# A splat and wavelet kernel: one exponent table and one ratio per axis for the kernel profiles, some products on GpSimd, the queues of the first tile in another order

**Profile.** The page is one execution under the profiler, slowest core; times in us unless marked ns, Lnnn a source line. Parts: engine busy times, 40 slices in busy tenths (PEclk is TensorE's granted clock), DMA queues, the critical chain, the costliest instruction groups (busy, mean ns, idle before and its releaser), DMA issues.

```text
span 233.5 us, 3447 instructions
## 1 busy us (share of the span) xinstructions
PE 199.6 (85%) x1329; PEld 127.2 (54%) x1329; DVE 187.7 (80%) x233; ACT 121.0 (52%) x231; POOL 123.5 (53%) x82
## 2 busy tenths in 40 slices
PE   0104888889999999999899995999996999999991
PEld 0003676558878988878544452444553445544450
DVE  1797988897299966999999999399999997625384
ACT  2436997620887639312599832772248422632231
POOL 0667999950910054000039994519996099993000
PEclk9999999999999999999999998899999999999999
DMA  7999600000006080000000599996522888249767
GB/s 186 229 245 215 141 3 0 0 3 11 4 8 206 8 192 8 0 0 3 0 1 3 79 218 248 215 222 128 121 51 52 203 152 152 51 104 211 190 182 177
DMA packets 12036, 24.62 MB, mean 105 GB/s; under 512 B 5602, under 2 KB 6644, under 8 KB 10996
## 3 DMA queue, kind: packets, MB, share of 16 engines
q1 hardware_dynamic: 8612, 19.18, 36.6%
q10 hardware_dynamic: 3408, 5.22, 9.8%
HBM read 6.11 MB, written 4.72 MB: 46 GB/s over the span
## 4 chain that ended last, share of the span: by engine, by line
PE 51%; DVE 25%; POOL 8%; ACT 8%; DMA 4%; SPq 2%; issue 1%; ACTq 0%; DVEq 0%
PE psum L949 25%; PE psum L1018 20%; DVE psum L1180 18%; POOL kt L545 7%; DMA x_sb<-in_x_dram 4%; PE psum L914 3%; ACT kt L774 2%; DVE xt_u L1203 2%; ACT psum L746 2%; SPq L435 1%; DVE small L1056 1%; DVE x_sb L1101 1%; ACT kt L673 1%; ACT xh_t L690 1%; PE psum L975 1%
## 5 line engine op out<-in xcount | busy, mean ns | idle before, releaser
L1018 PE MATMUL psum<-xt_u,cv_t 128*128 128x480 f16 (+1 forms) x540 | 106.3, 360 | 5.8 <-ACT xt_u L757 3.9
L1018 PEld LDWEIGHTS psum<-xt_u,cv_t 128*128 128x128 f16 x540 | 53.0, 99 | 58.5 <-issue 5.4
L949 PE MATMUL psum<-kt,xt_u 128*128 128x280 f16 (+14 forms) x648 | 76.2, 274 | 3.3 <-POOL kt L545 3.1
L949 PEld LDWEIGHTS psum<-kt,xt_u 128*128 128x128 f16 x648 | 59.0, 99 | 18.4 <-POOL kt L545 3.5
L1180 DVE SCALAR_TENSOR_TENSOR psum<-xh_t,dwc,psum 128x768 f32<-128x768 f32 (+1 forms) x36 | 64.7, 1820 | 4.4 <-ACT psum L746 3.7
L774 ACT ACTIVATE kt<-psum,small 128x10 f32<-128x10 f32 (+7 forms) x84 | 30.2, 447 | 41.2 <-PE psum L1018 40.5
L701 ACT ACTIVATE r_sb<-psum,small 128x480 f32<-128x480 f32 (+1 forms) x20 | 12.0, 636 | 27.4 <-PE psum L949 27.4
L1180 DVE SCALAR_TENSOR_TENSOR acc<-xh_t,dwc,acc 128x768 f32<-128x768 f32 (+1 forms) x12 | 21.7, 1838 | 3.2 <-ACT acc L746 2.9
L381 POOL TENSOR_TENSOR r_sb<-x_sb 128x1152 f32<-128x1152 f32 x2 | 5.3, 2637 | 30.4 <-DVE x_sb L1101 30.4
L593 POOL TENSOR_TENSOR hp<-kt 128x1152 f32<-128x1152 f32 x3 | 9.1, 3021 | 14.0 <-DMA kt<-kt 13.9
L914 PE MATMUL psum<-cst,xh_t 128*128 128x128 f32 x72 | 12.6, 301 | 4.3 <-DVE xh_t L1296 2.8
(11 more groups left out here) (133 smaller groups left out, 213.1 us busy)
## 6 DMA issues: line engine op xcount, KB each, us to landing
ht<-hp SPq DMA_DIRECT2D x15, 288.0 KB, 5.5
kt<-kt ACTq DMA_DIRECT2D x12, 288.0 KB, 5.0
r_sb<-x_sb SPq DMA_DIRECT2D x12, 288.0 KB, 6.9
out_dram<-r_sb SPq DMA_DIRECT2D x12, 288.0 KB, 4.5
x_sb<-in_x_dram SPq DMA_DIRECT2D x4, 576.0 KB, 13.9
x_sb<-in_x_dram SPq DMA_DIRECT2D x4, 288.0 KB, 6.0
x_sb<-in_x_dram SPq DMA_DIRECT2D x4, 192.0 KB, 7.7
cvw<-in_L_conv_cv_w_dram SPq DMA_DIRECT2D x1, 576.0 KB, 16.4
```

The source lines that it names most:

```text
L949: last = pe.matmul(o[:, lo - r0:hi - r0, c0:c1], xt[:, xs, t % 2, n, :], src[:, lo - ROWS[a][0]:hi - ROWS[a][0], :], start=(first and (xs, ...
L1018: last = pe.matmul(o[:, h0 - r0:h1 - r0, c0:c1], cv_t[:, ws, t, :], u[:, b % 2, us, h0 + dr:h1 + dr, c0 + dc:c1 + dc], start=(t == TAP_ORD ...
```

**Starting point.**

| | before |
|---|---|
| median of 3 runs | 235.65 us (235.36 to 235.77) |
| the profiled execution: its time, its span | 235.25 us, 233.5 us |
| mean granted clock of TensorE | 0.992 of full speed |
| busy: TensorE, VectorE, GpSimd, ScalarE | 199.6, 187.7, 123.5, 121.0 us |
| chain that ended last, by engine | TensorE 51%, VectorE 25%, GpSimd 8%, ScalarE 8%, DMA 4% |
| GpSimd's remainders, line 545 | 10 of 1.500 us and 8 of 1.715 us mean |
| table of constants read first | 492.5 KB |

**Task.**

```python
x = x + splat(group_norm(x), sigma_x, sigma_y, opacity)
x = x + wavelet_conv(group_norm(x), ...)          # Haar, 3x3 depthwise, 1x1, 3x3, GELU, inverse Haar

def splat(inp, sigma_x, sigma_y, opacity):
    ax = linspace(-5, 5, 21)
    z = -0.5 * (ax[i] ** 2 / sigma_x ** 2 + ax[j] ** 2 / sigma_y ** 2)
    kernel = exp(z) / (2 * pi * sigma_x * sigma_y)
    kernel = kernel / kernel.max(axis=(1, 2))             # one 21 x 21 table per pixel
    kt = bilinear_translate(pad(kernel, 48, 48), tx, ty)  # (1 - f) * g[n] + f * g[n + 1] on either axis
    out = einsum('bpc,phw->bchw', colors * opacity, kt)
    return clip(out, 0, 1)
```

**Change tried.** The bilinear weights leave the tables: each axis has one table of exponents (with a very negative one outside the Gaussian), and a profile is `e[n] + ratio * e[n + 1]` by one operation for a block; the two factors (1 - f) are multiplied into the opacity. The axis profiles, GpSimd's before on the column axis, are made by VectorE; GpSimd makes the products of chunks 1 to 3 and, ahead of the first normalisation, the remainders of chunks 0 and 1, with that of chunk 2 between its scale and its pixels. VectorE makes product 0 ahead of the moments, and the remainders of chunks 11, 15 and 17. The scale of the normalisation comes from one power, with the factor 256 folded into the variance. The high parts 0 and 1 on ScalarE stand in the first pixels' statistics, and the turns, high parts and remainders of tiles 0 and 1 in another order. The table of constants has 449 columns instead of 985.

```diff
+NEVER = -1e34
+
+
 def profile_tables(blocks, width, start, pixel):
 
     first = (PATCH - K) // 2
-    arg = np.zeros((P, blocks, width + 1), np.float32)
-    w0 = np.zeros((P, blocks, width), np.float32)
-    w1 = np.zeros((P, blocks, width), np.float32)
+    arg = np.full((P, blocks, width + 1), NEVER, np.float32)
+    part = np.zeros((P, blocks), np.float64)
     for p in range(P):
         for k in range(blocks):
+            part[p, k] = shift(pixel(p, k)) - np.floor(shift(pixel(p, k)))
             for h in range(width + 1):
-                y = start[k] + h + shift(pixel(p, k))
-                n = int(np.floor(y)) - first
+                n = int(np.floor(start[k] + h + shift(pixel(p, k)))) - first
                 if 0 <= n < K:
                     arg[p, k, h] = -0.5 * (-5.0 + 10.0 * n / (K - 1)) ** 2
-                if h < width:
-                    w0[p, k, h] = (1 - (y - np.floor(y))) * (0 <= n < K)
-                    w1[p, k, h] = (y - np.floor(y)) * (0 <= n + 1 < K)
-    return [t.reshape(P, -1) for t in (arg, w0, w1)]
+    return arg.reshape(P, -1), part
...
+    argy, party = profile_tables(NA, NRW, [r[0] for r in ROWS], lambda p, a: RB * a + p // CB)
+    argx, partx = profile_tables(NJ, NCW, [c[0] for c in COLS], lambda p, j: CB * j + p % CB)
+    both = ((1 - partx)[:, :, None] * (1 - party)[:, None, :]).reshape(P, CH)
     parts = [np.eye(P, dtype=np.float32)]
-    parts += profile_tables(NA, NRW, [r[0] for r in ROWS], lambda p, a: RB * a + p // CB)
-    parts += profile_tables(NJ, NCW, [c[0] for c in COLS], lambda p, j: CB * j + p % CB)
-    parts += [(-2.0 / PIX * (k == 0)).astype(np.float32)[:, None], np.full((P, 1), -0.5, np.float32)]
+    parts += [(-2.0 / PIX * (k == 0))[:, None], np.full((P, 1), -0.5), np.full((P, 1), GN_EPS / XS ** 2)]
+    parts += [argy, argx, party / (1 - party), partx / (1 - partx), both]
     parts += [inverse.reshape(P, P), edge_table()]
-    return np.ascontiguousarray(np.concatenate(parts, axis=1))
-
-
-CONST_W = P + NA * (3 * NRW + 1) + NJ * (3 * NCW + 1) + 2
+    return np.ascontiguousarray(np.concatenate([t.astype(np.float32) for t in parts], axis=1))
+
+
+TABLES = P + 3
+CONST_W = TABLES + NA * (NRW + 1) + NJ * (NCW + 1) + NA + NJ + CH
+LATER = GR * PATCH + 2 * P + 1 + EDGE_W
+POOL_PRODUCTS = 4
...
+        pool_rows = sb("pool_rows", [P, POOL_PRODUCTS, NRW])
...
-        ty = prof[:, PT:PT + CH * NRW].rearrange("p (j a h) -> p j a h", j=NJ, a=NA)
-        tx = prof[:, PT + CH * NRW:PT + CH * (NRW + NCW)].rearrange("p (j a w) -> p j a w", j=NJ, a=NA)
...
-        ey = psum[:, 2 * 512:2 * 512 + EY].rearrange("p (j a h) -> p j a h", j=NJ, a=NA)
-        gy = psum[:, 4 * 512:4 * 512 + CH * NRW].rearrange("p (j a h) -> p j a h", j=NJ, a=NA)
+        ey = prof[:, 0:EY].rearrange("p (j a h) -> p j a h", j=NJ, a=NA)
...
-        FIRST_TURNS = {1: 3, 4: 4}
-        NEXT_TURNS = [{5: 0, 6: 1, 7: 2, 10: 3, 11: 4}, {12: 0, 13: 1, 14: 2, 16: 3, 17: 4},
+        FIRST_TURNS = {0: 3, 6: 4}
+        NEXT_TURNS = [{6: 0, 8: 1, 9: 2, 12: 3, 13: 4}, {12: 0, 13: 1, 14: 2, 16: 3, 17: 4},
...
-        HI_AFTER = {0: [(0, 0)], 1: [(0, 1)], 2: [(0, 2)], 4: [(0, 3)], 6: [(0, 4)],
-                    11: [(1, 0)], 12: [(1, 1)], 13: [(1, 2)], 15: [(1, 3)], 16: [(1, 4)]}
-        LO_AFTER = {2: [(0, 0)], 3: [(0, 1)], 4: [(0, 2)], 6: [(0, 3)], 8: [(0, 4)],
-                    12: [(1, 0)], 13: [(1, 1)], 14: [(1, 2)], 16: [(1, 3)], 17: [(1, 4)]}
-        RIGHT_AFTER = 6
+        HI_AFTER = {4: [(0, 2)], 5: [(0, 3)], 9: [(0, 4), (1, 0)], 13: [(1, 1)], 14: [(1, 2)],
+                    16: [(1, 3)], 17: [(1, 4)]}
+        LO_AFTER = {4: [(0, 0), (0, 1)], 7: [(0, 2), (0, 3)], 12: [(0, 4), (1, 0)], 15: [(1, 1)]}
+        RIGHT_AFTER = 7
         POOL_RESULTS = 2
+        VECTOR_LO = (11, 15, 17)
...
-            sp.wait_ge(gx_done, 1)
...
-                rstd, scale, bias = (gn1[:, 8 * q + n:8 * q + n + 1] for n in range(3))
-                mean, var, negm = (gn1[:, 8 * q + n:8 * q + n + 1] for n in (3, 4, 7))
+                scale, bias = (gn1[:, 8 * q + n:8 * q + n + 1] for n in (1, 2))
+                mean, var = (gn1[:, 8 * q + n:8 * q + n + 1] for n in (3, 4))
                 pool.wait_ge(var1, q + 1)
-                link(pool.tensor_tensor(rstd, var, mhalf, ALU.pow))
-                pool.tensor_scalar(scale, rstd, XS, None, ALU.mult)
-                pool.tensor_scalar(bias, mean, rstd, -XS, ALU.mult, ALU.mult).then_inc(scale1, 1)
+                pool.tensor_tensor(scale, var, mhalf, ALU.pow).then_inc(scale1, 1)
                 pool.wait_ge(scale1, q + 1)
+                pool.tensor_scalar(bias, mean, scale, -1.0, ALU.mult, ALU.mult).then_inc(bias1, 1)
                 if q:
                     pool.wait_ge(tr_done, TB)
+                else:
+                    kernel_lo(2)
+                pool.wait_ge(bias1, q + 1)
                 out_, in_ = norm_tile(q, 0, *((0, HALF) if q else (2 * NORM, 3 * NORM)))
                 pool.tensor_scalar(out_, in_, scale, bias, ALU.mult, ALU.add).then_inc(xh_pool, 1)
+
+            def mean_columns(q):
+
+                mean, negm = (gn1[:, 8 * q + n:8 * q + n + 1] for n in (3, 7))
                 pool.tensor_scalar(negm, mean, -1.0, None, ALU.mult)
                 pool.tensor_scalar(mom[:, MOM * q + MOM - 1:MOM * (q + 1)], mean, 0.5, None,
                                    ALU.mult).then_inc(negm_done, 1)
+
+            def kernel(n):
+
+                a, j = n // NJ, n % NJ
+                nr, nc_ = ROWS[a][1] - ROWS[a][0], COLS[j][1] - COLS[j][0]
+                dst = slot(n).rearrange("p (r c) -> p r c", c=nc_)
+                pool.tensor_tensor(dst, pool_rows[:, n, 0:nr].unsqueeze(2).to_broadcast([P, nr, nc_]),
+                                   gx[:, j, a, 0:nc_].unsqueeze(1).to_broadcast([P, nr, nc_]),
+                                   ALU.mult).then_inc(prod_pool, 1)
...
-            pool.wait_ge(ex_done, 1)
-            link(pool.tensor_tensor(tx, ex[:, :, :, 0:NCW], by_col(wx0, NCW), ALU.mult))
-            link(pool.tensor_tensor(gx, ex[:, :, :, 1:NCW + 1], by_col(wx1, NCW), ALU.mult))
-            link(pool.tensor_tensor(gx, gx, tx, ALU.add))
-            pool.wait_ge(opn_done, 1)
-            pool.tensor_tensor(gx, gx, each(ov, NCW), ALU.mult).then_inc(gx_done, 1)
+            for b in range(PB):
+                own, other = (ident[:, 64 * b + 32 * n:64 * b + 32 * (n + 1)].unsqueeze(2).to_broadcast([P, 32, 4])
+                              for n in range(2))
+                pool.tensor_tensor(spread[:, P * b:P * (b + 1)].rearrange("p (c k) -> p c k", k=4), own, other,
+                                   ALU.add).then_inc(spread_done, 1)
+            pool.wait_ge(prod_rows, 1)
+            pool.wait_ge(gx_done, 1)
+            kernel(1)
+            kernel(2)
+            kernel_lo(0)
+            kernel(3)
+            kernel_lo(1)
             normalise(0)
-            for n in range(CH):
-                kernel_lo(n)
+            for n in range(3, CH):
+                if n not in VECTOR_LO:
+                    kernel_lo(n)
+            mean_columns(0)
             pool.wait_ge(x_in[2], 32 * PB)
             normalise(1)
+            mean_columns(1)
...
+                kernel_hi(0)
+                kernel_hi(1)
...
-            first_pixels()
-
             def kernel_hi(n):
-                act.wait_ge(prod_done, n + 1)
+                if 0 < n < POOL_PRODUCTS:
+                    act.wait_ge(prod_pool, n)
+                else:
+                    act.wait_ge(prod_done, n - POOL_PRODUCTS + 2 if n else 1)
                 act.activation(kt[:, 0, KOFF[n]:KOFF[n + 1]], slot(n), ACT.Copy).then_inc(kt_hi_done, 1)
...
-                act.wait_ge(scale1, q + 1)
+                act.wait_ge(bias1, q + 1)
...
-            for n in range(CH):
+            first_pixels()
+            kernel_hi(2)
+            kernel_hi(3)
+            normalise(0, 0)
+            pixels_hi(0, 0)
+            pixels_hi(0, 1)
+            for n in range(POOL_PRODUCTS, CH):
                 kernel_hi(n)
-                if n == 0:
-                    normalise(0, 0)
                 if n == RIGHT_AFTER:
...
-                if t == 0:
-                    pe.wait_ge(kt_lo_done, n + 1)
+                if t == 0 and n in VECTOR_LO:
+                    pe.wait_ge(kt_lo_dve, VECTOR_LO.index(n) + 1)
+                elif t == 0:
+                    pe.wait_ge(kt_lo_done, n + 1 - len([m for m in VECTOR_LO if m < n]))
...
-                dve.tensor_tensor(diff, own[:, 0:1], other[:, 0:1], ALU.subtract)
+                dve.tensor_scalar(diff, other[:, 0:1], own[:, 0:1], 0.5 / XS, ALU.subtract, ALU.mult)
                 link(dve.tensor_tensor(both, own, other, ALU.add))
-                dve.tensor_scalar(half, diff, diff, 0.25, ALU.mult, ALU.mult)
-                link(dve.tensor_scalar(both, both, 0.5, None, ALU.mult))
-                dve.scalar_tensor_tensor(var, var, GN_EPS, half, ALU.add, ALU.add).then_inc(var1, 1)
```

(94 more changed lines are left out.)

**Forecast.** The prediction took GpSimd to bound the kernel where the change acts, with TensorE's chain behind it; 3.2 us of TensorE's idle time plus 0.5 us of earlier start made 3.7 us, so 231.9 us, between 229.9 and 234.6.

**Outcome.** The kernel now needs 0.59% less time.

| | before | after |
|---|---|---|
| median | 235.58 us | 234.26 us |
| ratio, 95% interval | | 0.9941 (0.9925 to 0.9957) |
| the profiled execution: its time, its span | 235.25 us, 233.5 us | 235.01 us, 233.2 us |
| busy: TensorE, VectorE, GpSimd, ScalarE | 199.6, 187.7, 123.5, 121.0 us | 198.8, 195.5, 121.6, 120.8 us |

The kernel became faster by 1.3 us, in the forecast direction and inside the range, but by about a third of the 3.7 us that were forecast. VectorE is busy 7.8 us longer. Of the twenty executions of the kernel after ten took 233.3 to 233.9 us at mean granted clocks of 0.990 to 0.997, nine 234.6 to 235.1 us at 0.983 to 0.990, and one, which the ratio leaves out, 236.87 us; the median lies between the two groups, whose own medians are 2.1 and 0.7 us under the kernel before. The profiled execution is of the second group, and a fall of TensorE's clock shows in its stages.

A forecast was written before the change was run, and what follows sets the result against it.

The forecast's parts named there:

- GpSimd bounds tile 0: Tile 0's products: GpSimd is busy 26.28 of 27.0 us, and the chain runs through 16.82 us of its remainders.
- twelve remainders behind the normalisation: GpSimd behind the pixels' normalisation: twelve remainders, 18 to 19 us, instead of eighteen, 28 us, ending about 7 us sooner.
- TensorE gets back 3.2 of its 4.2 us without work in tile 0: TensorE in tile 0's products: of 4.2 us without work, 3.2 us come back.
- The scale is ready sooner and smaller tables bring the pixels earlier: Ahead of tile 0's products: one or two small operations fewer before the scale, and pixels a little earlier, 0.5 us together.
- Early products and remainders on GpSimd don't overrun the moments: GpSimd ahead of the normalisation: its added early work fits; in the slower case it overruns the moments by 2 us.
- VectorE gains 3.1 us of products and pays 2.6 us for three remainders: VectorE in tile 0: loses four products, 3.1 us, gets three remainders, 2.6 us; nearly even, ending last beside TensorE.
- The slack of 3 us ahead of the next pair's first turn: Tile 1: the next pair's pixels were normalised at 60.7 us and first turned at 63.9 us, so the gain is kept.
- From there the chain is TensorE's and moves as a whole: Behind the next pair's first turn: TensorE sets the chain, so the whole 3.7 us is passed on.
- The way to the other side that the prediction named: Tile 0: GpSimd's early work overruns the moments, VectorE holds up turned pixels, tile 0 ends no earlier: 236.3 us; slower 0.10.

The follow-up runs named there:

- the collision alone: The kernel before, with GpSimd's column sums of tile 0 held until VectorE has added tile 1's upper rows: 240.01 us, ratio 1.0172.
- the kernel with the hold alone: The kernel after, with GpSimd's column sums of tile 0 held until VectorE has made those of tile 1's upper rows: 233.07 us, ratio to before 0.9892.

**Why the prediction was right in direction and wrong in size.**

The main cause of the measured outcome: the change made tile 0 end 5.4 us sooner (its last two clippings began at 45.1 us instead of 50.5), and only 1.3 us of that reached the end (234.26 for 235.58 us), since the rest was lost between 58 and 83 us in VectorE's queue. There VectorE's column sums met GpSimd's and stood still, 2.45 and 2.56 us instead of 0.65 each. TensorE waited 2.32 us for the turned pixels behind them, and in the profiled execution its clock fell to 1.2 GHz for a time (granted 0.50, then 0.65 over two microseconds each), another 1.7 us. With GpSimd's sums held behind VectorE's the kernel took 233.07 us, 1.2 us less by the medians (the two intervals just overlap). With the scaling of the last convolution's weights moved out of VectorE's way as well it took 232.24 us, 3.5 us under the kernel before measured beside it (235.75 us).

That these 3.5 us come near the 3.7 us forecast doesn't bear out the forecast's sum: tile 0's lead was 5.4 us and not 3.7, and some two microseconds of it are lost in this kernel too. Nor was the measured time inside the forecast range (229.9 to 234.6 us) by the forecast path; it lies near the upper end, behind a loss that had no term.

- **GpSimd bounds tile 0, and twelve remainders behind the normalisation, priced at 18 to 19 us instead of 28 for eighteen, end about 7 us sooner: right in the end, the price too low.** The last remainder ended at 43.4 us instead of 49.9. The twelve took 22.0 us (21.4 to 43.4); by the prices named they would have ended 9 to 10 us sooner, not 7.
- **TensorE gets back 3.2 of its 4.2 us without work in tile 0: right.** Its work in that window rose from 22.80 to 25.99 us of 27.0. Together with 1.0 us more ahead of the window (4.02 for 2.99 us from 16.6 to 23.4 us) the lead became larger than the 3.7 us named.
- **The scale is ready sooner and smaller tables bring the pixels earlier, 0.5 us together: right, a little more.** TensorE's first turn began at 19.36 us instead of 20.14.
- **Early products and remainders on GpSimd don't overrun the moments: right.** The moments' scale was begun at 18.01 us, for 18.22 us before.
- **VectorE gains 3.1 us of products and pays 2.6 us for three remainders, nearly even: mis-sized.** The products given up were 2.99 us, but the remainders took 5.07 us (2.19, 1.40 and 1.48), and the fourteen products left about 0.06 us more each. VectorE, the fuller queue, was through with tile 0 at 44.4 us, later than the 43.5 us before. The elements were priced at the rate of an operation with one input in PSUM, 0.64 us for 468. That rate isn't what was wrong: the column sums, with both inputs in SBUF, took 0.65 us for 480 when GpSimd stood aside. What the price left out is that a remainder of the products has both inputs in SBUF, as GpSimd's have, and that GpSimd was at work. Two of GpSimd's remainders beside them grew as well, to 2.33 and 2.00 us from 1.58 and 1.55. The pixels' remainders, with one input in PSUM, stayed at 0.68 us beside GpSimd's work.
- **The slack of 3 us ahead of the next pair's first turn holds the lead: nearly right.** That turn came 4.25 us sooner, with a wait of 0.97 us for GpSimd's normalised pixels: their scale hangs on VectorE's moments, which came only 1.0 us sooner (56.2 for 57.2 us).
- **From there the chain is TensorE's and moves as a whole: this step failed.** The rows of the kernel before showed TensorE without a wait behind tile 0, and that was read as TensorE alone setting the time. It only meant that VectorE arrived in time. VectorE's own work behind tile 0 began no sooner (records of the next pair at 45.0 us for 44.3), so TensorE, four microseconds ahead, ran into it. A hint stood there ahead of the result: VectorE was busy 24.57 of 27.0 us in tile 0's window, more than TensorE, and the prediction used that figure for tile 0 and not for what follows. GpSimd's sums, too, had run from 61.0 to 65.2 us, while VectorE waited until 64.1 us for the clipped output; with that output there 5.4 us sooner, and GpSimd's sums 0.4 us later, the sums of both coincided.

The way to the other side that the prediction named, VectorE as the fuller queue holding up the turned pixels, is what came, but it struck the next pair's pixels behind tile 0 and not tile 0 itself, which ended 5.4 us sooner.

That the two engines hold each other up was shown without the change: the kernel before, with GpSimd's sums delayed into VectorE's, took 240.01 us, 4.1 us more, with two of VectorE's sums at 2.45 and 2.56 us and a wait of 2.73 us on TensorE (in the traced execution 2.6 of the 4.0 us lie behind the sums). The Trainium skill states it, in "SBUF — State Buffer", section "Who interferes with whom": a VectorE instruction with two inputs in SBUF contends with a GpSimd instruction that reads SBUF. The traces agree: VectorE's sums ended about 0.5 us behind GpSimd's, both times.

The second loss lay behind the first. With GpSimd's sums held and nothing else, VectorE waited 2.19 us for a scale on its way through DRAM (11.8 us from VectorE's giving it out to its return), and TensorE 1.88 us behind that. The move of the work that needs it removed both waits; by the medians it gave 0.8 us, with intervals that overlap by a little. In the kernel before, where nothing waited there, the same move cost 1.5 us (237.2 us). So this too is a limit that only the lead brought to light.

How much of the 1.3 us comes from each part of the change isn't settled. With GpSimd's sums held, the kernel took 234.41 us when all remainders were left on GpSimd, beside 233.07 with three on VectorE, but the intervals of the two overlap. Why the clock fell in some executions and not in others stays open: it stayed at full speed behind the wait of 2.73 us in the one traced execution with the collision alone.

**What to carry to other kernels.**

When a change makes one engine's stage shorter, write down for each other engine when it begins the work behind that stage: a lead lasts only as far as the slowest of these moves too, and "no wait in the old trace" only tells that it was just in time. Price an operation by its operands' places as well as by its elements: one with two SBUF inputs beside a GpSimd that reads SBUF can take several times as long as alone (2.5 for 0.65 us here). After moving work in time, look for pairs of such operations that now coincide, and order them by which one is waited for.

**What the runs showed of the hardware that was not expected.**

- A VectorE operation of ten elements, all in SBUF and with a per-partition scale, took 2.36 us while GpSimd ran its last two remainders, and 0.23 us with GpSimd idle. It ended with the second of them, at 46.1 us behind 46.0, so it stood through the rest of one GpSimd instruction and the whole of the next. In the kernel before it took 0.40 us beside GpSimd's remainders, and ended with the first of them (44.4 behind 44.3 us).
- 128 values of four bytes written to DRAM took 7.98 us and the read back to all partitions 3.82 us, with the pixels' transfers already over (DMA share 0.02 from 56 to 66 us in the kernel with the hold alone).
- A fall of TensorE's clock didn't cost the same everywhere. The profiled execution of the kernel before has one too (granted 0.58 and 0.57 over two microseconds each from 144 to 148 us), but there the chain that ended last runs through VectorE and ScalarE, so by the chain it cost nothing; in the kernel after it lay on TensorE's stretch of the chain, behind the wait at 67.5 us, and cost 1.7 us.
